# Spreading the side work of a mixture-of-experts kernel over more expert steps

## The chip, the cores and the metric

One core of a Trainium2 chip runs the whole program. The metric is the device time of one launch in microseconds (us). The engines are TensorE (PE; its weight loads are listed apart as PEld), VectorE (DVE), ScalarE (ACT), GpSimd (POOL) and SyncE (SP), which here only issues DMAs.

## The reference

```python
    def _L0_cond_ref(inputs, initial_state):
        rates = jax.nn.relu(inputs) * DT
        c = initial_state[:, None, :] + jnp.cumsum(rates, axis=1)
        fl = jnp.floor(c)
        prev = jnp.concatenate([jnp.floor(initial_state)[:, None, :], fl[:, :-1, :]], axis=1)
        return (fl - prev) / DT
...
        shared = jax.nn.silu(xf @ w1) * (xf @ w3) @ w2
        s = jax.nn.sigmoid((jnp.concatenate([xf, tf], axis=-1) @ router_W).astype(jnp.float32))
        sel_scores = s + router_bias
        _, topk_idx = jax.lax.top_k(sel_scores, K)
        s_sel = jnp.take_along_axis(s, topk_idx, axis=1)
        denom = s_sel.sum(axis=1, keepdims=True)
        gates = jnp.where(denom > 1e-09, s_sel / (denom + 1e-09), 1.0 / K).astype(x.dtype)
        combine = jnp.zeros((N, E), x.dtype).at[jnp.arange(N)[:, None], topk_idx].add(gates)
        h = jax.nn.gelu(jnp.einsum('nc,ech->enh', xf, W1e), approximate=False)
        y = jnp.einsum('enh,ehc->enc', h, W2e)
        routed = jnp.einsum('ne,enc->nc', combine, y)
        return ((shared + routed) / (N_SHARED + K)).reshape(Bb, Tt, C)
    x = x + _L0_cond_ref(x, cond_1024)
    x = x + _L1_cond_ref(x, cond_1024, ...)
```

x is 16 x 256 x 256, so 4096 tokens of 256 channels. Every token goes through a shared network of width 512, and through the two of eight experts (width 256) that the router picks; all in float32.

## The kernel before

The tokens are cut into 8 groups of 512, g = 0 to 7, and into 4 routing rounds of two groups, r = 0 to 3. A group is first put through its **front end**: relu (make_rates, ACT), running sum (L693, DVE), floors (round_up on ACT, then four kinds of DVE operations), which gives x1. PE then turns x1 into token rows (to_rows(g, half), L1232; ACT copies them to SBUF in copy_rows) and multiplies it by the router's weights (logits, L1220).

A **round of routing** follows for each two groups: keep_logits (DVE), scores (ACT, a sigmoid, which needs another activation table than Gelu), choose (DVE, the two best experts by one-hot), ranks (PE, L1241 to L1243, how many tokens stand ahead of each one), place (DVE, L798 to L816; its last operation writes slot_i, the row in x_slots for each token and choice). Then POOL **scatters** the round's rows to x_slots in HBM: 8 tiles of 128 tokens, two indirect DMAs each (L380), 16 in a round. tile_list (DVE) counts the filled tiles of 128 rows of each expert and writes the list of tiles that a stage may run.

PE runs the shared network for groups 0 to 3, then the **experts** in 36 steps of two tiles, then the shared network for groups 4 to 7, beside which POOL gathers the experts' results. The experts' steps are in 4 stages: stage 0 is steps 0 to 3, stage 1 is 4 to 11, stage 2 is 12 to 19, stage 3 is 20 to 35 (STAGE_END holds tiles, 8, 24, 40, 72). A stage may start when its round's list is made and all of its 16 scatters have landed: SP waits for both in load_tiles (L291), in order with its other work, and stage 3's first load also clears rows that pad the experts' last tiles (L282).

A step s on PE is: four transposes of the loaded rows (L1321), first products of the tiles of step s-1, four transposes of their Gelu output of step s-2 (L1371), second products of the tiles of step s-3, and then what experts_beside(s) names. Beside it ACT rounds (L636), applies Gelu (L641), rounds (L645) and copies y (L652), and DVE makes the low parts by one subtraction for each half step (L1117, L1125). ACT has an experts_beside(s) of its own. DVE draws its side work from a generator, stream(), whose yields are estimated times: after each subtraction beside(us) runs pieces of it until the given time is used up. EXPERT_FILL is that time.

SP's loop is store_y(s - 3), then load_tiles(s + 3). The rows are held in 4 buffers, so the loads run three steps ahead of PE.

Front ends, logits and routing of groups 6 and 7 and the last two rounds lie beside the experts' steps; those of the other groups mostly ahead of them. In a scatter, expert_step(s, late) holds each tile until a step: an early tile waits until PE's first products in step s are done, a late one until the second products in step s are done:

```python
        expert_step(5 * (r - 1) + t // 2, t % 2 == 1)
        pool.wait_ge(s_xev, 2 * g + 1 + t % TT // 2)
```

so that round 2 is held to steps 5 to 8 and round 3 to steps 10 to 13.

Of the kernel before, what the change touches and what calls it, by code (L numbers as in the profile page):

```python
# [11 lines left out]
def build_spiking_moe(nc, x_t, cond_t, router_w, router_b, w_all, out, x_slots, y_rows):  # L12
# [43 lines left out]
    with ctx:  # L56
# [287 lines left out]
        def _(pool):  # L344
# [17 lines left out]
            def expert_step(s, late):  # L362

                if late:
                    pool.wait_ge(s_edn, s - 2)
                else:
                    pool.wait_ge(s_eup, s)

            def scatter(r, first=0, end=RT):

                pool.wait_ge(s_slot, r + 1)
                for t in range(first, end):
                    g = (r * RT + t) // TT
                    if r < 2:
                        shared_step(2 + r, t)
                    else:
                        expert_step(5 * (r - 1) + t // 2, t % 2 == 1)
                    pool.wait_ge(s_xev, 2 * g + 1 + t % TT // 2)
                    for k in range(2):
                        nc.gpsimd.indirect_dma_start(  # L380
                            x_slots, bass.IndirectOffsetOnAxis(ap=slot_i[:, k, r * RT + t:r * RT + t + 1], axis=0),
                            base[:, rows_at(g) + t % TT, :], None).then_inc(s_scat[r], 16)
# [68 lines left out]
        def _(act_e):  # L451
            def make_rates(g, c):

                act_e.wait_ge(s_x[g % 4][c], 16 * (g // 4 + 1))
                after(act_e, s_scan[c], g)
                nc.scalar.activation(by_batch(rates[c])[:, :, 1:T + 1],
                                     x1k[g % 4][:, c, :].rearrange("p (b t) -> p b t", b=BG),
                                     ACT.Relu, scale=DT).then_inc(s_rate[c], 1)

            def round_up(g, c):  # L460

                act_e.wait_ge(s_cond, 16)
                act_e.wait_ge(s_scan[c], g + 1)
                after(act_e, s_spike[c], g)
                for b in range(BG):
                    nc.scalar.activation(by_batch(floors[c])[:, b, :], by_batch(sums[c])[:, b, :], ACT.Identity,
                                         bias=cond[:, c, BG * g + b:BG * g + b + 1]).then_inc(s_int[c], 1)
# [23 lines left out]
            def copy_rows(g, r):  # L491

                act_e.wait_ge(s_xt, 2 * g + r + 1)
                if g >= NS:
                    act_e.wait_ge(s_scat[(g - NS) // 2], 16 * 2 * RT)
                    act_e.wait_ge(s_base, 2 * (g - NS + 1))
                nc.scalar.activation(base[:, bass.ds(rows_at(g) + 2 * r, 2), :].rearrange("p t c -> p (t c)"),
                                     ps_t[:, :], ACT.Copy).then_inc(s_xev, 1)

            def scores(r):  # L500
                act_e.wait_ge(s_lsum, r + 1)
                nc.scalar.activation(score[:, r * RT:(r + 1) * RT, :], logit[:, :, :], ACT.Sigmoid).then_inc(s_score, 1)
# [97 lines left out]
            def experts_beside(s):  # L600

                if s == 0:
                    copy_rows(4, 0)
                elif s == 1:
                    copy_rows(4, 1)
                    round_up(6, 0)
                elif s == 2:
                    round_up(6, 1)
                    scores(2)
                elif s == 3:  # L610
                    copy_rows(5, 0)
                elif s == 4:
                    copy_rows(5, 1)
                    make_rates(7, 0)
                    make_rates(7, 1)
                elif s == 5:
                    round_up(7, 0)
                elif s == 6:
                    copy_rows(6, 0)
                    round_up(7, 1)  # L620
                elif s == 7:
                    copy_rows(6, 1)
                elif s == 8:
                    copy_rows(7, 0)
                    scores(3)
                elif s == 9:
                    copy_rows(7, 1)
                elif s == 24:
                    split(NS)
# [48 lines left out]
        def _(dve):  # L678
# [39 lines left out]
            def front_scans(g):  # L718
                for c in range(CC):
                    scan(g, c)  # L720
                    yield 1.33
# [284 lines left out]
            def stream():  # L1006

                yield from front_scans(1)
                yield from front_end(1, 0)
                yield from front_end(1, 1)  # L1010
                yield from front_scans(2)
                yield from front_end(2, 0)
                yield from front_end(2, 1)
                yield from keep_logits(0)
                yield from front_scans(3)
                yield from choose(0)
                yield from front_end(3, 0)
                yield from place(0)
                yield from front_end(3, 1)
                yield from front_scans(4)  # L1020
                yield from front_end(4, 0)
                yield from keep_logits(1)
                yield from front_end(4, 1)
                yield from choose(1)
                yield from place(1)
                yield from tile_list(0)
                yield from front_scans(5)
                yield from front_end(5, 0)
                yield from front_end(5, 1)
                yield from tile_list(1)  # L1030
                yield from front_scans(6)
                yield from keep_logits(2)
                yield from front_end(6, 0)
                yield from choose(2)
                yield from front_end(6, 1)
                yield from place(2)
                yield from front_scans(7)
                yield from front_end(7, 0)
                yield from front_end(7, 1)
                yield from tile_list(2)  # L1040
                yield from keep_logits(3)
                yield from choose(3)
                yield from place(3)
                yield from tile_list(3)
                yield from gates()
                yield from y_index()
# [6 lines left out]

            EXPERT_FILL = (1.1, 1.9)

            credit = [0.0]

# [54 lines left out]
            def experts():  # L1112
                for s in range(STEPS + 2):
                    if s < STEPS:
                        dve.wait_ge(s_exhi, s + 1)
                        after(dve, s_eup, s - 1)
                        nc.vector.tensor_tensor(xt_lo[s % 2].rearrange("p c s -> p (c s)"), ps_x[s % 2][:, :],  # L1117
                                                xt_hi[s % 2].rearrange("p c s -> p (c s)").bitcast(F32),
                                                ALU.subtract).then_inc(s_exlo, 1)
                    if s > 0:  # L1120
                        beside(EXPERT_FILL[s < 13])
                    if 2 <= s:
                        dve.wait_ge(s_ehhi, s - 1)
                        after(dve, s_edn, s - 3)
                        nc.vector.tensor_tensor(ht_lo[s % 2].rearrange("p c s -> p (c s)"), ps_h[s % 2][:, :],  # L1125
                                                ht_hi[s % 2].rearrange("p c s -> p (c s)").bitcast(F32),
                                                ALU.subtract).then_inc(s_ehlo, 1)
                    beside(EXPERT_FILL[s < 13])
                    if s == 24:
                        split_lo(NS)  # L1130

# [39 lines left out]
        def _(pe):  # L1171
# [153 lines left out]
            def experts_beside(s):  # L1325

                if s == 0:
                    to_rows(4, 0)
                    logits(4)
                elif s == 1:  # L1330
                    logits(5)
                    to_rows(4, 1)
                elif s == 3:
                    to_rows(5, 0)
                elif s == 4:
                    to_rows(5, 1)
                    ranks(2)
                elif s == 5:
                    to_rows(6, 0)
                    logits(6)  # L1340
                elif s == 6:
                    to_rows(6, 1)
                elif s == 7:
                    logits(7)
                    to_rows(7, 0)
                elif s == 8:
                    to_rows(7, 1)
                elif s == 9:
                    ranks(3)

            def experts():
# [85 lines left out]
```

## Time and profile before

| | us |
|---|---|
| median of 3 runs | 393.4 (391.86 to 393.86) |
| the profiled execution | 393.4 |
| its span | 391.6 |
| PE busy in the span | 321.7 (82%) |
| DVE, ACT, POOL busy | 239.0, 193.4, 151.6 |
| first expert step to the first step of stage 1 | 115.36 to 135.31 |
| first steps of stages 2 and 3 | 183.35 and 221.19 |

The span is what the profiler saw from the first to the last instruction, and the execution's own time is 1.8 us longer. A timeline row has the start, the time from its first start to its last end, the engine, line and operands, how many instructions it merges (x), and in brackets how long the engine had been idle and what ended that. Matmuls overlap, so the distance from one start to the next is what they cost.

### The profile page before, as it was taken

How to read it: one execution, taken by the hardware profiler on the slowest of the kernel's cores; microseconds unless marked ns; L12 is line 12 of the kernel's file. 1: busy time of each engine (PE TensorE's matmuls, PEld its weight loads, DVE VectorE, ACT ScalarE, POOL GpSimd, SP SyncE). 2: the span in 40 equal slices, each digit the busy share in tenths (PEclk: the TensorE clock that was granted, in tenths of full speed). 3: DMA queues.
4: the chain of work that ended last, by engine and by line, in shares of the span. 5: the costliest groups of instructions: out<-in, count | busy, mean ns of one | idle time of the engine just before them, and what ended most of it. 6: DMA issues, size and time to landing. Idle time of an engine off the chain costs nothing.

```text
span 391.6 us, 7282 instructions
## 1 busy us (share of the span) xinstructions
PE 321.7 (82%) x2140; PEld 295.6 (75%) x2140; DVE 239.0 (61%) x495; ACT 193.4 (49%) x320; POOL 151.6 (39%) x170
## 2 busy tenths in 40 slices
PE   0199999997969798879998499999999867896950
PEld 0078988885859798779998499999987746685850
DVE  4649869989686799478833033433323665567743
ACT  5747687675533966455565056665553212231310
POOL 2401102673787117706720000000004777777770
PEclk9998999998966999878999599999999989898975
DMA  7976154758754245434754424444322455445442
GB/s 243 300 210 151 46 130 108 213 133 244 131 175 153 83 135 177 167 117 155 234 180 135 156 87 149 144 141 125 121 80 75 134 152 153 148 151 154 142 138 74
DMA packets 38788, 58.19 MB, mean 149 GB/s; under 512 B 5216, under 2 KB 29792, under 8 KB 38752
## 3 DMA queue, kind: packets, MB, share of 16 engines
q1 hardware_dynamic: 29872, 30.98, 25.1%
q0 software_dynamic: 8880, 26.75, 24.6%
q8 instruction: 20, 0.33, 0.3%
q14 instruction: 16, 0.13, 0.1%
HBM read 33.59 MB, written 24.12 MB: 147 GB/s over the span
## 4 chain that ended last, share of the span: by engine, by line
PE 51%; POOL 11%; issue 10%; DMA 10%; DVE 7%; ACT 6%; SPq 3%; POOLq 0%; DVEq 0%; ACTq 0%
PE ps L1174 12%; PE ps L1175 12%; PE ps L1176 12%; POOL front L392 5%; PE ps_r L1220 4%; POOL xg L392 3%; PE ps L1321 3%; DMA w_lo<-w_all 2%; PE ps L1371 2%; PE ps_d L1321 2%; DMA base<-w_all 2%; PE ps_d L1371 2%; DMA xg<-y_rows,y_i 2%; POOL x_slots L380 1%; PE ps_t L1232 1%
## 5 line engine op out<-in xcount | busy, mean ns | idle before, releaser
L1174 PE MATMUL ps<-w_hi,parts 128*128 x288 | 89.4, 311 | 0.5 <-ACT works L652 0.4
L380 POOL DMA_INDIRECT x_slots<-base,slot_i x64 | 68.8, 1075 | 47.3 <-issue 29.3
L1175 PE MATMUL ps<-w_hi,parts 128*128 x288 | 83.2, 289 | 0.0
L1176 PE MATMUL ps<-w_lo,parts 128*128 x288 | 83.0, 288 | 0.0
L392 POOL DMA_INDIRECT xg<-y_rows,y_i x28 | 28.3, 1010 | 107.6 <-issue 107.3
L1174 PE MATMUL ps<-x_hi,w_hi 128*128 128x512 f32 x128 | 54.9, 429 | 10.3 <-DMA w_lo<-w_all 5.6
L1174 PEld LDWEIGHTS ps<-w_hi,parts 128*128 128x128 f32 x288 | 57.7, 200 | 1.0 <-issue 1.0
L1175 PEld LDWEIGHTS ps<-w_hi,parts 128*128 128x128 f32 x288 | 57.4, 199 | 0.0
L1176 PEld LDWEIGHTS ps<-w_lo,parts 128*128 128x128 f32 x288 | 56.9, 198 | 0.0
L1175 PE MATMUL ps<-x_hi,w_lo 128*128 128x512 f32 x128 | 53.5, 418 | 0.0
L1176 PE MATMUL ps<-x_lo,w_hi 128*128 128x512 f32 x128 | 53.4, 418 | 0.0
L1174 PE MATMUL ps_d<-w_hi,parts 128*128 128x256 f32 x128 | 38.3, 299 | 15.6 <-DVE parts L1079 15.6
L512 ACT ACTIVATE parts<-works 128x512 fp32r<-128x512 f32 x32 | 20.2, 630 | 50.8 <-DVE works L1072 50.1
L392 POOL DMA_INDIRECT front<-y_rows,y_i x36 | 36.9, 1025 | 11.0 <-issue 10.1
L1174 PEld LDWEIGHTS ps<-x_hi,w_hi 128*128 128x128 f32 x128 | 26.5, 207 | 16.9 <-issue 6.0
L1174 PEld LDWEIGHTS ps_d<-w_hi,parts 128*128 128x128 f32 x128 | 25.6, 200 | 17.9 <-ACT parts L512 14.7
L1176 PE MATMUL ps_d<-w_lo,parts 128*128 128x256 f32 x128 | 37.4, 292 | 0.0
L1175 PE MATMUL ps_d<-w_hi,parts 128*128 128x256 f32 x128 | 37.3, 292 | 0.0
L1072 DVE TENSOR_TENSOR works<-works,ps 128x512 f32<-128x512 f32 x32 | 21.8, 682 | 22.7 <-ACT works L507 22.7
L652 ACT ACTIVATE works<-ps 128x512 f32<-128x512 f32 x36 | 21.5, 598 | 27.7 <-PE ps L1176 27.7
L507 ACT ACTIVATE works<-ps 128x512 f32<-128x512 f32 x32 | 18.9, 592 | 32.9 <-PE ps L1176 32.8
L641 ACT ACTIVATE works<-ps 128x512 f32<-128x512 f32 x36 | 21.5, 598 | 27.5 <-PE ps L1176 27.4
(133 smaller groups left out, 625.8 us busy)
## 6 DMA issues: line engine op xcount, KB each, us to landing
xg<-x_slots SPq DMA_DIRECT2D x72, 128.0 KB, 2.2
y_rows<-works SPq DMA_DIRECT2D x36, 256.0 KB, 2.2
w_lo<-w_all POOLq DMA_DIRECT2D x11, 512.0 KB, 7.2
x<-x_t SPq DMA_DIRECT2D x16, 256.0 KB, 4.0
xg<-w_all POOLq DMA_DIRECT2D x8, 512.0 KB, 7.9
out<-base SPq DMA_DIRECT2D x16, 256.0 KB, 2.4
base<-w_all SPq DMA_DIRECT2D x3, 512.0 KB, 7.2
x_slots<-zeros SPq DMA_DIRECT2D x1, 1024.0 KB, 19.4
```

Of the source, the lines that this page charges most:

```text
L380: nc.gpsimd.indirect_dma_start(x_slots, bass.IndirectOffsetOnAxis(ap=slot_i[:, k, r * RT + t:r * RT + t + 1], axis=0), base[:, rows_at(g) ...
L392: nc.gpsimd.indirect_dma_start(yv[par][:, 2 * t + k, :], None, y_rows, bass.IndirectOffsetOnAxis(ap=y_i[:, k, 2 * u + t:2 * u + t + 1], ax ...
L507: nc.scalar.activation(act[:, b % 2, :], ps[2 * (b % 2)][:, :], ACT.Silu).then_inc(s_act, 1)
L512: nc.scalar.activation(hid_hi[:, b, :], hid[:, b % 2, :], ACT.Copy).then_inc(s_hhi, 1)
L641: nc.scalar.activation(gelu[:, (s - 1) % 2, :], ps[1][:, :], ACT.Gelu).then_inc(s_ege, 1)
L652: nc.scalar.activation(y_sb[:, (s - 3) % 2, :], ps[3][:, :], ACT.Copy).then_inc(s_ey, 1)
L1072: nc.vector.tensor_tensor(hid[:, b % 2, :], act[:, b % 2, :], ps[2 * (b % 2) + 1][:, :], ALU.mult).then_inc(s_hid, 1)
L1174: nc.tensor.matmul(out, x_hi, w_hi, start=start, stop=False, skip_group_check=True)
L1175: nc.tensor.matmul(out, x_lo, w_hi, start=False, stop=False, skip_group_check=True)
L1176: return nc.tensor.matmul(out, x_hi, w_lo, start=False, stop=stop, skip_group_check=True)
L1220: last = nc.tensor.matmul(ps_r[:, at + t * E:at + (t + 1) * E], x1k[g % 4][:, c, t * P:(t + 1) * P], rw[:, c, :], start=(c == 0), stop=(c ...
L1321: last = nc.tensor.transpose(ps_x[s % 2][:, c * 2 * P + u * P:c * 2 * P + (u + 1) * P], xg[:, s % XR, u, c * P:(c + 1) * P], ident[:, :])
```

## The change

The same instructions run, in another order. In both experts_beside functions the side work of groups 6 and 7 is moved to later steps: to_rows and logits of group 6 from steps 5 and 6 to 8 and 9, those of group 7 from steps 7 and 8 to 14 to 16, ranks(2) from step 4 to 7, ranks(3) from step 9 to 16. The DVE fill is 1.1 at every half step, where it was 1.9 in steps 0 to 12; tile_list(2) stands ahead of group 7's front end in the stream. The scatters of round 2 are held to steps 8 to 11, those of round 3 to steps 16 to 19.

```diff
-                        expert_step(5 * (r - 1) + t // 2, t % 2 == 1)
+                        expert_step(STAGE_END[r - 1] // 2 - 4 + t // 2, t % 2 == 1)
...
                 elif s == 1:
                     copy_rows(4, 1)
-                    round_up(6, 0)
-                elif s == 2:
-                    round_up(6, 1)
-                    scores(2)
                 elif s == 3:
                     copy_rows(5, 0)
+                    round_up(6, 0)
                 elif s == 4:
                     copy_rows(5, 1)
+                    round_up(6, 1)
+                elif s == 5:
+                    scores(2)
+                elif s == 6:
                     make_rates(7, 0)
                     make_rates(7, 1)
...
+                elif s == 14:
+                    scores(3)
+                elif s == 16:
                     copy_rows(7, 0)
-                    scores(3)
-                elif s == 9:
+                elif s == 17:
                     copy_rows(7, 1)
...
                 yield from place(2)
+                yield from tile_list(2)
                 yield from front_scans(7)
                 yield from front_end(7, 0)
                 yield from front_end(7, 1)
-                yield from tile_list(2)
...
-            EXPERT_FILL = (1.1, 1.9)
...
-                        beside(EXPERT_FILL[s < 13])
+                        beside(1.1)
...
                 elif s == 4:
                     to_rows(5, 1)
+                elif s == 7:
                     ranks(2)
-                elif s == 5:
+                elif s == 8:
                     to_rows(6, 0)
                     logits(6)
-                elif s == 6:
+                elif s == 9:
                     to_rows(6, 1)
-                elif s == 7:
+                elif s == 14:
                     logits(7)
+                elif s == 15:
                     to_rows(7, 0)
-                elif s == 8:
+                elif s == 16:
                     to_rows(7, 1)
-                elif s == 9:
                     ranks(3)
```

DVE, where round 2's slots are made. Before, from the second subtraction of step 4 (L1125) to slot_i, in step 5:

```order
L1125 TENSOR_TENSOR parts<-ps,parts 128x512
L709 TENSOR_TENSOR front<-front 128x2x256
L715 SCALAR_TENSOR_TENSOR x_2<-front,x_2 128x512
L798 TENSOR_TENSOR slot_e<-ps_r,first_e 128x64
L1117 TENSOR_TENSOR parts<-ps_d,parts 128x512
L804 TENSOR_SCALAR n_i<-ps_r 128x8
L809 TENSOR_TENSOR hot_s<-hot,slot_e 128x64 x2
L813 TENSOR_REDUCE slot_f<-hot_s 128x2x8
L816 CAST slot_i<-slot_f 128x2x8
```

With the change (its lines are three higher there, one higher at the subtractions), the same place is in step 8, between and behind the step's two subtractions (L1118 and L1126):

```order
L718 SCALAR_TENSOR_TENSOR x_2<-front,x_2 128x512
L1118 TENSOR_TENSOR parts<-ps,parts 128x512
L801 TENSOR_TENSOR slot_e<-ps_r,first_e 128x64
L807 TENSOR_SCALAR n_i<-ps_r 128x8
L812 TENSOR_TENSOR hot_s<-hot,slot_e 128x64
L1126 TENSOR_TENSOR parts<-ps,parts 128x512
L812 TENSOR_TENSOR hot_s<-hot,slot_e 128x64
L816 TENSOR_REDUCE slot_f<-hot_s 128x2x8
L819 CAST slot_i<-slot_f 128x2x8
```

slot_i has moved from behind the first subtraction of step 5 to behind the second of step 8.

PE, where ranks(3) stands. Before, at the end of step 9, ahead of step 10's transposes:

```order
L1176 MATMUL ps<-w_lo,parts 128x256
L1241 MATMUL ps_r<-member,earlier 128x64
L1242 MATMUL ps_r<-prefix,mask 128x64
L1243 MATMUL ps_r<-prefix,mask 128x8
L1299 TENSOR_LOAD exp_i
L1299 ISA x8
L1321 MATMUL ps<-ident,xg 128x128 x4
```

With the change, at the end of step 16, behind to_rows(7, 1):

```order
L1177 MATMUL ps<-w_lo,parts 128x256
L1233 MATMUL ps_t<-ident,x_3 128x128 x4
L1242 MATMUL ps_r<-member,earlier 128x64
L1243 MATMUL ps_r<-prefix,mask 128x64
L1244 MATMUL ps_r<-prefix,mask 128x8
L1322 MATMUL ps_d<-ident,xg 128x128 x4
```

ranks(3) is seven steps later and directly follows the last rows of group 7. On DVE the first operation that reads it (slot_e) stands between the two subtractions of step 16, and slot_i right behind the second.

## Rows read from the trace of the kernel before

**Rows 1.** PE's timeline, steps 4 to 21 (start, us, engine, line, operation, idle before)
```profile
135.31 0.66 PE L1321 MATMUL ps<-ident,xg 128*128 128x128 f32 x4 [2.15 <-DMA xg<-x_slots]
...
139.03 0.60 PE L1232 MATMUL ps_t<-ident,x 128*128 128x128 f32 x4
140.00 0.43 PE L1241 MATMUL ps_r<-member,earlier 128*128 128x64 f32 x2 [0.38 <-DVE prefix L788]
...
140.69 0.64 PE L1321 MATMUL ps_d<-ident,xg 128*128 128x128 f32 x4
...
144.39 0.60 PE L1232 MATMUL ps_t<-ident,x 128*128 128x128 f32 x4
144.83 1.85 PE L1220 MATMUL ps_r<-rw,x 128*128 128x8 f32 x16
146.53 0.63 PE L1321 MATMUL ps<-ident,xg 128*128 128x128 f32 x4
...
151.70 0.63 PE L1232 MATMUL ps_t<-ident,x 128*128 128x128 f32 x4 [1.27 <-ACT base L497]
...
183.35 0.63 PE L1321 MATMUL ps<-ident,xg 128*128 128x128 f32 x4
...
199.28 0.63 PE L1321 MATMUL ps<-ident,xg 128*128 128x128 f32 x4
...
206.81 0.63 PE L1321 MATMUL ps<-ident,xg 128*128 128x128 f32 x4
...
221.19 1.12 PE L1321 MATMUL ps<-ident,xg 128*128 128x128 f32 x4 [6.83 <-DMA xg<-x_slots]
...
227.50 0.60 PE L1321 MATMUL ps_d<-ident,xg 128*128 128x128 f32 x4
```

**Rows 2.** POOL's timeline, last scatter of round 1, and rounds 2 and 3
```profile
127.90 0.97 POOL L380 DMA_INDIRECT x_slots<-base,slot_i  x1 [0.30 <-issue]
145.37 1.71 POOL L380 DMA_INDIRECT x_slots<-base,slot_i  x1 [16.50 <-DVE slot_i L816]
...
151.99 0.97 POOL L380 DMA_INDIRECT x_slots<-base,slot_i  x1 [0.30 <-issue]
...
166.49 0.97 POOL L380 DMA_INDIRECT x_slots<-base,slot_i  x1 [0.30 <-issue]
177.50 0.96 POOL L380 DMA_INDIRECT x_slots<-base,slot_i  x1 [10.04 <-issue]
...
197.44 0.97 POOL L380 DMA_INDIRECT x_slots<-base,slot_i  x1 [0.30 <-issue]
```

**Rows 3.** SP's waits for a scatter round, by line: first and last end
```profile
L291 SPq EVENT_SEMAPHORE  x2: 17/17/17, 130.9 to 170.9; - x2
```

**Rows 4.** SP's timeline, store_y(14), ahead of stage 3
```profile
207.49 0.38 SPq L307 DMA_DIRECT2D y_rows<-works  x1
```

**Rows 5.** ACT's timeline around scores(3)
```profile
165.39 1.28 ACT L502 ACT_TABLE_LOAD   x1
...
168.74 0.60 ACT L641 ACTIVATE works<-ps 128x512 f32<-128x512 f32 x1
```

**Rows 6.** DVE's timeline, place(3), and a second subtraction in step 16
```profile
172.07 0.23 DVE L798 TENSOR_TENSOR slot_e<-ps_r,first_e 128x64 f32<-128x64 f32 x1 [0.34 <-PE ps_r L1243]
...
172.33 0.46 DVE L809 TENSOR_TENSOR hot_s<-hot,slot_e 128x64 f32<-128x64 f32 x2
...
173.14 0.17 DVE L816 CAST slot_i<-slot_f 128x16 int32<-128x16 f32 x1
...
202.44 0.69 DVE L1125 TENSOR_TENSOR parts<-ps,parts 128x512 fp32r<-128x512 f32 x1 [1.17 <-ACT parts L645]
```

**Rows 7.** Busy time by stage, step 20 (PE, PEld, DVE, ACT, POOL, clock, DMA, GB/s)
```profile
221.20:227.50 6.30, 6.30 (x32) 6.30 (x33) 1.38 (x2) 1.80 (x3) 0.00 (x0) 0.56 0.40 127
```

**Rows 8.** The chain of waits ahead of stage 0
```profile
105.85 4.68 DMA x_slots<-base,slot_i
...
115.36 1.12 PE ps L1321 x4
```

More of the change, by code:

```diff
@@ L605, in experts_beside @@
                     copy_rows(4, 1)
-                    round_up(6, 0)
-                elif s == 2:
-                    round_up(6, 1)
-                    scores(2)
                 elif s == 3:
                     copy_rows(5, 0)
+                    round_up(6, 0)
                 elif s == 4:
                     copy_rows(5, 1)
+                    round_up(6, 1)
+                elif s == 5:
+                    scores(2)
+                elif s == 6:
                     make_rates(7, 0)
                     make_rates(7, 1)
-                elif s == 5:
+                elif s == 9:
+                    copy_rows(6, 0)
+                elif s == 10:
+                    copy_rows(6, 1)
+                elif s == 11:
                     round_up(7, 0)
-                elif s == 6:
-                    copy_rows(6, 0)
+                elif s == 12:
                     round_up(7, 1)
-                elif s == 7:
-                    copy_rows(6, 1)
-                elif s == 8:
+                elif s == 14:
+                    scores(3)
+                elif s == 16:
                     copy_rows(7, 0)
-                    scores(3)
-                elif s == 9:
+                elif s == 17:
                     copy_rows(7, 1)
@@ L1127, in experts @@
                                                 ALU.subtract).then_inc(s_ehlo, 1)
-                    beside(EXPERT_FILL[s < 13])
+                    beside(1.1)
                     if s == 24:
@@ L1330, in experts_beside @@
                 elif s == 1:
+                    to_rows(4, 1)
                     logits(5)
-                    to_rows(4, 1)
                 elif s == 3:
@@ L1336, in experts_beside @@
                     to_rows(5, 1)
+                elif s == 7:
                     ranks(2)
-                elif s == 5:
+                elif s == 8:
                     to_rows(6, 0)
                     logits(6)
-                elif s == 6:
+                elif s == 9:
                     to_rows(6, 1)
-                elif s == 7:
+                elif s == 14:
                     logits(7)
+                elif s == 15:
                     to_rows(7, 0)
-                elif s == 8:
+                elif s == 16:
                     to_rows(7, 1)
-                elif s == 9:
                     ranks(3)
```

## The prediction

> **What bounds the kernel now.** I read the timeline of TensorE (PE) first, from the first expert step to the last, because PE is the engine that never rests long there. An expert step s begins with the four L1321 transposes; I number the steps by them. The reader is to see the distance between step starts, and what stands between them [rows 1]. Steps 16 to 18 hold nothing but expert work: 199.28 to 206.81 is two steps, 3.77 us each. From step 4 (135.31) to step 12 (183.35) the eight steps take 48.04 us, 17.9 more than 8 x 3.77. Part of the surplus is PE work that the change moves but keeps: a to_rows is 0.44 (144.39 to 144.83), a logits 1.70 (144.83 to 146.53), a ranks 0.69 (140.00 to 140.69). The rest is waiting and steps run at the lower clock.
>
> Then the timeline of POOL, for the scatters. A round is 16 indirect DMAs, and POOL issues one about every 1.3 us whatever the pacing waits say: 145.37 to 166.49 is 15 intervals (21.12), 177.50 to 197.44 is 15 more (19.94), mean 20.5 [rows 2]. That is 5.4 clean steps for one round. A stage of experts can't begin before its round has landed, since load_tiles waits for all 16.
>
> Then SP, which carries that wait. Its wait for the round (L291) ended at 130.9 and 170.9 [rows 3]. The first belongs to stage 1: last issue 127.90 [rows 2], landed 130.9, PE's step 4 at 135.31 [rows 1]. So **from the last scatter issue to the stage's first step is 7.41 us**: 3.0 landing, the rest SP's register loads, the tile's DMA and its landing. Stage 2 doesn't wait: its round was landed by 170.9 and step 12 came at 183.35. Stage 3 waits too, for something else: SP passes store_y(14) at 207.49 [rows 4], then has the pads to clear in its own order, and PE starts step 20 at 221.19, 13.7 later and after 6.83 idle. Its round was issued by 197.44, over 20 us earlier. Today the scatters bind neither stage 2 nor stage 3, and have about 9 and 16 us to spare: 183.35 - 7.41 - 166.49 = 9.5, 221.19 - 7.41 - 197.44 = 16.3.
>
> **The change, part by part.** The work set is the same; only the step at which each piece stands, and the steps at which scatters may start, move.
>
> Steps 0 to 3: side work of groups 4 and 5 stays; step 4 is bound by round 1, which is not touched. tile_list(1) ends after the third VectorE (DVE) step block rather than between the second and third, some 5 us later, still ahead of the 130.9 at which the round lands. Cost 0, step 4 at 135.31.
>
> Steps 4 to 8, with less side work: step 4 ends at 139.03 + 0.44, so step 5 at 139.5 (before 140.69; ranks(2) no longer stands there). Three clean steps (11.3), and ranks(2) at the end of step 7 (0.69) with its prefix long made. One new wait: scores(2) now stands at the end of ScalarE's (ACT) step 5, and its sigmoid brings two table loads. ACT gets there about 4.5 after the step's start (PE's last product at 3.8, then the copy of y), and from the first load to the end of the next Gelu is 3.95 (165.39 to 169.34, [rows 5]): 8.5. PE wants that Gelu done for its products in step 7, 7.9 after the start of step 5. I charge PE 0.6 (bounds 0, if ACT is early, and 2.6, both loads in full). Step 8 starts at 139.5 + 11.3 + 0.69 + 0.6 = **152.1**.
>
> Round 2 of the scatter: its first DMA needs slot_i. In the new order the last ops of place(2) stand behind the second DVE subtraction (L1125) of step 8. That subtraction starts 3.16 after its step (202.44 against 199.28) and takes 0.69; the second hot_s, slot_f and slot_i behind it take 0.75 (172.56 to 173.31, halving the x2 row) [rows 6]. Slots at 156.7, the first issue 0.3 later [rows 2]: **157.0**, against 145.37 before. The new pacing, steps 8 to 11, would allow it from the first products of step 8, about 154, so it isn't what binds; POOL's own rate is. Last issue 157.0 + 20.5 = 177.5, and 7.41 more gives **step 12 at 184.9**. PE's steps 8 to 11 need 4 x 3.77 + 1.70 + 2 x 0.44 + 1.27 (to_rows(6,1) right behind copy_rows(6,0), the row at 151.70) = 18.9, so PE is through at 171.0 and stands still for 14 us. All of the gain is given back: 184.9 against 183.35, +1.6.
>
> SP stands in that wait from its iteration 9 on, with store_y(7) and store_y(8) queued behind it. ACT needs them only for the copy of tile 9, in step 12, so this costs nothing further.
>
> Steps 12 to 16: PE restarts at the lower clock, as in step 20 (221.19 to 227.50 is 6.31, granted clock 0.56, nearer 1.2 than 2.4 GHz [rows 7]). Then 3.77, 3.77 + 1.70 (logits(7)), 3.77 + 0.44: step 16 at 184.9 + 6.31 + 3.77 + 5.47 + 4.21 = **204.7**; before it was 199.28.
>
> Round 3: ranks(3) now stands at the very end of PE's step 16, behind to_rows(7,1), which itself waits 1.27 for copy_rows(7,0): 3.77 + 1.27 + 0.44 = 5.5 after the step's start. DVE reaches place(3) before that (behind the first subtraction of step 16) and waits. With ranks 0.87 later on DVE's side, the four ops up to slot_f 1.05 [rows 6], the subtraction 0.69 and slot_i, slots are ready 8.2 after the step's start, first issue 0.3 later: 213.2. Before, round 3 began at 177.50. Last issue 233.7, **step 20 at 241.1**. PE would be ready at 204.7 + 17.5 = 222.2 and idles 19 us. The pads no longer matter: they would be cleared by about 225. Step 20 slips by 241.1 - 221.19 = **19.9**.
>
> Behind step 20 nothing moves: the step after the restart is slow in both, gates and y_index are done by step 22 and needed after step 35. The smaller DVE fill (1.1 for 1.9) is hidden: a step has two subtractions (1.4) and 2.2 of fill, in 3.77.
>
> Sum: the profiled execution took 393.4 us (span 391.6, 1.8 around it), which is also the median of the runs. 393.4 + 19.9 = 413.3, taken as **413**.
>
> For the landing at a stage's start the trace has 127.90 to 130.9, 3.0 us. The Trainium skill, page DMA: Bandwidth & Descriptors, section Anatomy of one DMA — SWDGE (gpsimd) path, fits a DMA from GpSimd as 2.0 us plus bytes / 436e3, an estimated 2.3 us for 128 KB. By it both stages would start 0.7 earlier and the sum would be 411.9; the measured row decides, so I keep 413.
>
> **Rivals.**
> Faster, the change does what its shape suggests: rounds 2 and 3 fit beside the steps. Then step 12 follows step 11 at 171.0 instead of 183.35, the restart cost is gone, and step 18 comes six steps later, at 171.0 + 6 x 3.77 + 1.70 + 0.44 + 2.4 = 198.2; the SP chain behind store_y(14) (0.7 after step 18, then 13.7 to PE) sets step 20 at 212.6, 8.6 earlier: **385**. It decides by round 2's last issue: that must lie before 171.0 - 7.4 = 163.6, with slots at 156.7 and 20 us of issuing. Nothing supports it. Chance 0.03.
> Only round 2 binds: step 12 as forecast, but round 3 is hidden behind the pads' chain. Step 18 at 204.7 + 6.2 + 3.8 = 214.7, step 20 at 229.1, +7.9: **401**. It needs round 3's last issue by 221.7, 12 us earlier than my sum. Chance 0.05.
> Slow issues: the first scatter of round 2 took 1.71 us instead of 0.97 [rows 2], beside a busy DVE; the first four of that round took 1.65 from one to the next, by (151.99 - 145.37) / 4. If all go so, a round takes 24.8 and the two add 4.3 each: **422**. Against it: the 15 intervals of round 3 average 1.33, and 151.99 to 166.49 is 11 intervals at 1.32. Chance 0.10. The Trainium skill, page SBUF — State Buffer, section Who interferes with whom, says that VectorE and GpSimd share a port pair, held for a whole instruction, so one blocks the other. By it the late rounds, beside less DVE work, would issue no slower than before, which leaves my sum where it is and speaks against 422.
> A later chain: stage 0's last issue at 105.85 needed 4.68 to land and 9.5 to PE's 115.36 [rows 8], beside weight loads that are over by now. At both stages this adds 4.2: **417**, inside the forecast's range.
>
> **How the numbers follow.** Forecast 413, own range 408 to 418: low with 19.1 per round (every interval 1.275) and no 0.6 wait, high with the later chain; chance 0.82. Fast 0.03, one round only 0.05, slow issues 0.10. The range takes in part of the last: 406 to 420. A measurement of this kernel tells about 0.5% (2 us) from no change. Faster 0.03, same 0.01, slower 0.96.
>
> **What would show it.** Right: PE idle 12 to 16 us before step 12 and 16 to 22 us before step 20, both ended by the DMA of xg; POOL in two runs of 16 issues with 0.30 gaps, starting near 157 and 213; the first released by slot_i. Steps 5 to 8 at about 3.8 each. Wrong: step 12 before 180, or an idle before step 20 that is ended by the pads (SP's L294 last). If round 2 starts later than 159, the ACT wait in step 5 was underestimated; if PE's restart step takes less than 5 us, 2 us of the sum are gone.

## The result, and the profile after

| | kernel before | kernel with the change |
|---|---|---|
| median of 3 timed runs | 393.4 us (391.86 to 393.86) | 413.01 us (412.75 to 413.07) |
| profiled execution, its own time | 393.4 us | 410.6 us |
| its span | 391.6 us | 408.6 us |

The ratio is 1.0506, with a 95% interval of 1.0461 to 1.0552: slower by about 19.6 us. The profiled execution is 2.4 us below the median of the timed runs, so what follows explains 17.2 us (410.6 - 393.4) of the difference row by row. Run again in a later session beside the kernel before, the same changed kernel gave 1.0418 (1.0351 to 1.0486). Medians here and below are over all timed runs; the ratios leave out the slower state that some runs of a kernel fall into.

The page of the changed kernel: the span, three lines of the slices (tenths of 40 equal slices, 10.2 us each; PEclk is TensorE's granted clock), then two groups by line (busy, mean ns | idle before them, and what ended most of it).

```profile
span 408.6 us, 7282 instructions
...
PE   0299999979689898709986069999999869796960
...
POOL 2301112763874005720027500000001777777770
PEclk9998999998959999957999559999999997898975
...
L380 POOL DMA_INDIRECT x_slots<-base,slot_i x64 | 68.4, 1069 | 82.2 <-DVE slot_i L819 61.8
...
L1322 PE MATMUL ps<-ident,xg 128*128 128x128 f32 x72 | 12.7, 305 | 33.0 <-DMA xg<-x_slots 31.3
```

The reader is to see the two 0 slices of PE in the middle, with clock digits of 5 and 7, and of 5 and 5, in them and in the slices right behind. Under them the two groups say it as sums: POOL stood 61.8 us until slot_i was there, and the first transposes of a step stood 31.3 us until a tile of xg had landed.

PE's timeline (start, duration, engine, line, operation, and in brackets the idle time ahead of it). The transposes are L1322 now; the rows answer to [rows 1].

```profile
134.15 0.66 PE L1322 MATMUL ps<-ident,xg 128*128 128x128 f32 x4 [1.04 <-DMA xg<-x_slots]
...
147.04 0.38 PE L1175 MATMUL ps<-w_hi,parts 128*128 x1 [0.72 <-ACT works L644]
...
151.08 0.63 PE L1322 MATMUL ps<-ident,xg 128*128 128x128 f32 x4
...
183.01 1.11 PE L1322 MATMUL ps<-ident,xg 128*128 128x128 f32 x4 [11.74 <-DMA xg<-x_slots]
...
202.93 0.60 PE L1322 MATMUL ps<-ident,xg 128*128 128x128 f32 x4
...
208.06 0.63 PE L1233 MATMUL ps_t<-ident,x 128*128 128x128 f32 x4 [1.27 <-ACT base L497]
...
238.40 1.11 PE L1322 MATMUL ps<-ident,xg 128*128 128x128 f32 x4 [17.26 <-DMA xg<-x_slots]
```

These are steps 4, 8, 12, 16 and 20, with the two small waits that the prediction named. Step 8 comes at 151.08 where it came at 159.01, 8 us sooner: 1.2 of that is the earlier step 4, and 6.8 is what the lighter steps saved (16.93 from step 4, where it was 23.70). Step 12 comes at 183.01, against 183.35 before: nothing of it is left. Step 20 comes at 238.40, against 221.19.

POOL's timeline, first and last scatter of rounds 2 and 3, and one slow issue in the middle; it answers to [rows 2].

```profile
155.91 0.97 POOL L380 DMA_INDIRECT x_slots<-base,slot_i  x1 [27.40 <-DVE slot_i L819]
...
170.10 1.77 POOL L380 DMA_INDIRECT x_slots<-base,slot_i  x1 [0.30 <-issue]
...
175.99 0.97 POOL L380 DMA_INDIRECT x_slots<-base,slot_i  x1 [0.30 <-issue]
...
211.31 0.97 POOL L380 DMA_INDIRECT x_slots<-base,slot_i  x1 [34.35 <-DVE slot_i L819]
...
231.50 0.96 POOL L380 DMA_INDIRECT x_slots<-base,slot_i  x1 [0.31 <-issue]
```

Round 2 starts 10.5 us later than before (145.37) and round 3 starts 33.8 us later (177.50). Both are released by slot_i, and they last 20.08 and 20.19 us, where they lasted 21.12 and 19.94.

DVE's timeline, where those slots are made, answers to [rows 6]:

```profile
155.46 0.17 DVE L819 CAST slot_i<-slot_f 128x16 int32<-128x16 f32 x1
...
209.29 0.22 DVE L801 TENSOR_TENSOR slot_e<-ps_r,first_e 128x64 f32<-128x64 f32 x1 [4.20 <-PE ps_r L1244]
...
210.87 0.16 DVE L819 CAST slot_i<-slot_f 128x16 int32<-128x16 f32 x1
```

In step 16 DVE stood 4.20 us for ranks(3), then needed 1.7 us more until slot_i was written (209.29 to 211.03). SP's side, its wait for a round by line, then its timeline, answers to [rows 3, 4]:

```profile
L291 SPq EVENT_SEMAPHORE  x2: 17/17/17, 130.0 to 178.4; - x2
```

```profile
213.62 0.38 SPq L307 DMA_DIRECT2D y_rows<-works  x1
...
216.74 5.66 SPq L282 DMA_DIRECT2D x_slots<-zeros  x8
...
235.44 0.92 SPq L301 DMA_DIRECT2D xg<-x_slots  x2
```

Stage 1 waited for its round until 130.0 and stage 2 until 178.4, 2.4 us after round 2's last issue. The pads were out by 222.4 (216.74 + 5.66), yet the loads of step 20 went only at 235.44: the pads, which set step 20 before, don't set it now. What SP waited for instead stands in its waits (us in total, times, longest), and then in the chain of work that ended last. L269 is the load of the row addresses that stands right behind the waits:

```profile
SPq L269 <- DMA x_slots<-base,slot_i: 9.9, 1, 9.9
```

```profile
231.50 2.40 DMA x_slots<-base,slot_i
...
233.92 0.30 SPq L269
```

SP stood 9.9 us until the last scatter of round 3, issued at 231.50, had landed.

Busy time by stretch (PE, PEld, DVE, ACT, POOL, then clock, DMA share, GB/s), the two restarts, answers to [rows 7]:

```profile
183.01:189.51 6.50, 6.50 (x33) 6.50 (x33) 3.07 (x5) 1.79 (x3) 0.00 (x0) 0.54 0.41 123
...
238.40:244.55 6.15, 6.15 (x33) 6.15 (x33) 2.78 (x4) 1.79 (x3) 0.00 (x0) 0.58 0.43 131
```

Behind step 20 lies as much as before: 408.6 - 238.40 = 170.2, against 391.6 - 221.19 = 170.4. So the whole difference arose ahead of it.

### The profile page after: what moved, and what is told of

Its sections match the earlier page's. It is cut to its first block, busy times and chain, and to the rows that moved or that the text cites. A ratio compares the mean times of both kernels' runs of the same rounds, so it can differ in the third digit from the quotient of the medians.

```text
span 408.6 us, 7282 instructions
## 1 busy us (share of the span) xinstructions
PE 320.4 (78%) x2140; PEld 294.8 (72%) x2140; DVE 238.5 (58%) x495; ACT 193.2 (47%) x320; POOL 151.1 (37%) x170
## 4 chain that ended last, share of the span: by engine, by line
PE 30%; POOL 11%; issue 6%; DMA 5%; DVE 2%; ACT 1%; SPq 1%; POOLq 0%; DVEq 0%; ACTq 0%
PE ps L1175 8%; PE ps L1176 7%; PE ps L1177 7%; POOL front L392 5%; POOL xg L392 3%; POOL x_slots L380 3%; PE ps L1322 2%; PE ps L1373 1%; DMA xg<-y_rows,y_i 1%; PE ps_d L1322 1%; DMA x_slots<-base,slot_i 1%; PE ps_d L1373 1%; DMA xg<-x_slots 1%; DVE base L1004 1%; DMA front<-y_rows,y_i 1%
## 5 line engine op out<-in xcount | busy, mean ns | idle before, releaser
L380 POOL DMA_INDIRECT x_slots<-base,slot_i x64 | 68.4, 1069 | 82.2 <-DVE slot_i L819 61.8
L1175 PE MATMUL ps<-x_hi,w_hi 128*128 128x512 f32 x128 | 55.2, 431 | 10.2 <-DMA w_lo<-w_all 5.2
L1175 PEld LDWEIGHTS ps<-w_hi,parts 128*128 128x128 f32 x288 | 57.0, 198 | 1.9 <-issue 1.9
L1176 PEld LDWEIGHTS ps<-w_hi,parts 128*128 128x128 f32 x288 | 56.9, 197 | 0.0
L1175 PE MATMUL ps_d<-w_hi,parts 128*128 128x256 f32 x128 | 38.7, 303 | 14.4 <-DVE parts L1080 14.4
L1175 PEld LDWEIGHTS ps<-x_hi,w_hi 128*128 128x128 f32 x128 | 26.6, 208 | 16.8 <-issue 5.6
L1322 PE MATMUL ps<-ident,xg 128*128 128x128 f32 x72 | 12.7, 305 | 33.0 <-DMA xg<-x_slots 31.3
L1118 DVE TENSOR_TENSOR parts<-ps,parts 128x512 fp32r<-128x512 f32 x18 | 12.4, 688 | 44.9 <-ACT parts L639 44.7
L1175 PEld LDWEIGHTS ps_d<-w_hi,parts 128*128 128x128 f32 x128 | 26.0, 203 | 16.5 <-ACT parts L512 13.8
L507 ACT ACTIVATE works<-ps 128x512 f32<-128x512 f32 x32 | 18.9, 592 | 34.3 <-PE ps L1177 34.2
L655 ACT ACTIVATE works<-ps 128x512 f32<-128x512 f32 x36 | 21.5, 598 | 27.3 <-PE ps L1177 27.3
```

Of the source, the lines that this page charges most:

```text
L380: nc.gpsimd.indirect_dma_start(x_slots, bass.IndirectOffsetOnAxis(ap=slot_i[:, k, r * RT + t:r * RT + t + 1], axis=0), base[:, rows_at(g) ...
L507: nc.scalar.activation(act[:, b % 2, :], ps[2 * (b % 2)][:, :], ACT.Silu).then_inc(s_act, 1)
L655: nc.scalar.activation(y_sb[:, (s - 3) % 2, :], ps[3][:, :], ACT.Copy).then_inc(s_ey, 1)
L1175: nc.tensor.matmul(out, x_hi, w_hi, start=start, stop=False, skip_group_check=True)
L1176: nc.tensor.matmul(out, x_lo, w_hi, start=False, stop=False, skip_group_check=True)
L1322: last = nc.tensor.transpose(ps_x[s % 2][:, c * 2 * P + u * P:c * 2 * P + (u + 1) * P], xg[:, s % XR, u, c * P:(c + 1) * P], ident[:, :])
```

## The experiments

The theory: each late stage starts some 27 us (16 issues, then the landing and the load) after its slots, the slots are late because ranks and place moved, and so the rounds bind. The first rival: the moved pacing wait (the first hunk of the change) binds. The second: POOL's rate is not on the path. "Before" is the kernel before, run in the same session: 393.06, 393.5, 393.09 and 391.07 us in the four sessions. The distance between the starts of steps 4 and 20 is the reading that the start of a run disturbs least: 85.88 us before, 104.25 with the change.

### Which of the two causes binds

The changed kernel with the old pacing:

```diff
-                        expert_step(STAGE_END[r - 1] // 2 - 4 + t // 2, t % 2 == 1)
+                        expert_step(5 * (r - 1) + t // 2, t % 2 == 1)
```

> The changed kernel with the old holding steps of the scatters (rounds 2 and 3 held to steps 5 to 8 and 10 to 13), all else as changed. Theory (slots bind): both rounds are released by slot_i, in steps 8 and 16, so the holding steps never act and the time stays at 413 (411 to 414). Rival (the new holding steps bind): both rounds start earlier, and the time falls towards 393 to 400.

Measured: 410.42 us, ratio 1.0357 (1.022 to 1.0494). POOL's timeline, the first issues of rounds 2 and 3:

```profile
156.13 0.96 POOL L380 DMA_INDIRECT x_slots<-base,slot_i  x1 [27.40 <-DVE slot_i L819]
...
211.33 0.97 POOL L380 DMA_INDIRECT x_slots<-base,slot_i  x1 [34.04 <-DVE slot_i L819]
```

The rounds start where they did with the change, within 0.2 us, and step 4 to step 20 is 103.87. The pacing wait does nothing there. Then the same line alone, in the kernel before:

```diff
-                        expert_step(5 * (r - 1) + t // 2, t % 2 == 1)
+                        expert_step(STAGE_END[r - 1] // 2 - 4 + t // 2, t % 2 == 1)
```

> The kernel before with the new holding steps alone (8 to 11 and 16 to 19). Slots are made as early as before. Theory (a stage's start is its round's first issue plus 20 us of issuing plus 7 us): round 2 starts with step 8's first products, near 162, step 12 comes near 190, round 3 starts near 209.5 and step 20 comes near 236.6: 409 (405 to 412). Rival (scatters are off the path, the moved side work alone costs): 393.

Measured: 410.65 us, ratio 1.043 (1.0323 to 1.0537). POOL's timeline, then PE's:

```profile
164.12 0.97 POOL L380 DMA_INDIRECT x_slots<-base,slot_i  x1 [34.59 <-issue]
...
176.61 1.12 POOL L380 DMA_INDIRECT x_slots<-base,slot_i  x1 [2.60 <-PE ps L1176]
...
212.59 0.97 POOL L380 DMA_INDIRECT x_slots<-base,slot_i  x1 [25.41 <-issue]
```

```profile
192.97 1.12 PE L1321 MATMUL ps<-ident,xg 128*128 128x128 f32 x4 [11.14 <-DMA xg<-x_slots]
...
238.59 1.11 PE L1321 MATMUL ps<-ident,xg 128*128 128x128 f32 x4 [13.55 <-DMA xg<-x_slots]
```

Here the slots are as early as in the kernel before, and PE's steps hold the rounds instead. Step 20 comes at 238.59, against 238.40 with the whole change. So the change has two causes of about the same size (102.35 us from step 4 to step 20 with the pacing alone, 103.87 with the moved side work alone), and they don't add: either one alone costs all of it within the noise, and undoing the pacing alone gives nothing back. The first rival is wrong for the changed kernel and right for this half of it. Since each suffices, "what the pacing costs" has no single answer.

### Is POOL's issuing on the path?

The same fills behind every tile of rounds 2 and 3 (8 tiles each), in both kernels:

```diff
+                    if r >= 2:
+                        pool.wait_ge(s_cl, 1)
+                        for _ in range(3):
+                            after(pool, s_spent, spent[0])
+                            spent[0] += 1
+                            nc.gpsimd.memset(cond_rw[:, :, :, :].rearrange("p c b e -> p (c b e)"),
+                                             0.0).then_inc(s_spent, 1)
```

> The changed kernel with three small fills of a free tile on GpSimd behind each tile of rounds 2 and 3, an estimated 1.3 us per tile, so some 9 us per round before its last issue. Theory: both stage starts move in full, step 12 by 9 and step 20 by 18: about 431 (427 to 436). Rival (PE waits for SP's lists and pads, not for the issuing): 413.

> The same fills in the kernel before. Theory: round 2 had about 9.5 us to spare and round 3 16, so nearly nothing: 393 to 396. Rival (issuing is already on the path): 402 to 411.

Measured: with the change 424.85 us (421.99 to 427.26), 14.4 above the 410.42 of the changed kernel with the old pacing, in the same session, and 16.5 above the changed kernel's 408.31 of a later one; in the kernel before 393.84 us over 10 runs, ratio 1.0051 (1.0003 to 1.0098). POOL's timeline in the slowed changed kernel, round 2, and PE's at step 20:

```profile
159.36 0.97 POOL L383 DMA_INDIRECT x_slots<-base,slot_i  x1 [30.02 <-DVE slot_i L829]
...
161.60 1.06 POOL L391 MEMSET cond_rw<- 128x256 f32 x3
...
187.06 0.97 POOL L383 DMA_INDIRECT x_slots<-base,slot_i  x1 [0.30 <-issue]
```

```profile
256.38 1.11 PE L1332 MATMUL ps<-ident,xg 128*128 128x128 f32 x4 [25.26 <-DMA xg<-x_slots]
```

From first to last issue a round takes 27.70 us there, and the next 28.03: 15.5 more for the two. Steps 8 to 20 take 14.6 us more than in the changed kernel. In the kernel before the same work on the same engine costs some 2 us, barely above nothing: its step 20 came at 221.50, 6.81 after idling, as in [rows 1]. POOL's issuing is on the path in the one and beside it in the other, and the second rival falls. The size was missed: 424.85 is below my 427 to 436. Between a round's first and last issue stand 7 groups of fills. I had put a group at 1.3, some 9 us a round; it costs 1.18 (1.06, and 0.12 of gap), which is 8.3. Of that 0.6 and 0.4 came back, since no issue was stretched to 1.77 this time. And I had started from 413, where the changed kernel's later median is 408.31.

### Round 3 alone

Round 2 early again, round 3 as late as in the change:

```diff
                 elif s == 6:
                     copy_rows(6, 1)
-                elif s == 7:
-                    logits(7)
...
+                elif s == 14:
+                    logits(7)
+                elif s == 15:
+                    to_rows(7, 0)
+                elif s == 16:
+                    to_rows(7, 1)
                     ranks(3)
```

> Round 2 as early as in the kernel before (slots in step 5), round 3 as late as in the changed kernel (logits and rows of group 7 in steps 14 to 16, ranks(3) at the end of step 16); pads where they were. Theory (each round sets its own stage, and the two delays add): step 12 near 173, step 16 near 190.5, first issue of round 3 8.5 later, step 20 near 226: 398 (395 to 401), 5 more than before, 15 less than the changed kernel, that part being round 2's. Rival (round 2's delay alone costs, since the pads hide round 3): 385 or less.

Measured: 397.52 us over 10 runs, ratio 1.012 (1.0077 to 1.0164), inside the expectation. PE's timeline at steps 12 and 20:

```profile
174.25 0.81 PE L1323 MATMUL ps<-ident,xg 128*128 128x128 f32 x4 [2.41 <-DMA xg<-x_slots]
...
228.34 1.12 PE L1323 MATMUL ps<-ident,xg 128*128 128x128 f32 x4 [17.18 <-DMA xg<-x_slots]
```

The idle before step 20 is the same 17.2 us as with the whole change, but it starts 10 us earlier, because steps 4 to 12 now keep their gain. So of the slowdown some 4.4 us by the medians (6.0 by the profiles, from step 4 to step 20) come from round 3 alone, and the rest from round 2's lateness, which eats the gain of the lighter steps. Step 12 waited 2.41 us for xg here too, 7.62 behind round 2's last issue (166.63): even with its slots in step 5, round 2 binds stage 2 once the steps ahead of it are this light.

### What bound stage 3 before, and a faster kernel

The kernel before, the pads cleared in two halves behind the loads of SP's iterations 12 and 14:

```diff
-            def clear_pads():
-                sp.wait_ge(s_const, CONSTS)
-                for a in range(0, E, 4):
...
+            def clear_pads(a):
+                sp.wait_ge(s_list, STAGES)
...
-                    if n == STAGES - 1:
-                        clear_pads()
...
+                if s in PAD_STEPS:
+                    clear_pads(4 * PAD_STEPS.index(s))
```

> The kernel before; SP clears the pads in two halves, behind its loads of iterations 12 and 14, instead of ahead of stage 3's first load. Theory (in the kernel before the 13.7 us from store_y(14) to step 20 bind, and round 3 has 16 us to spare): step 20 follows step 19 at 214.3, and the slow restart of 2.5 goes too: 384 (382 to 387). Rival (round 3 or the list is next in line): 390 or more.

Measured: 384.84 us, ratio 0.9772 (0.9712 to 0.9832). SP's timeline, then PE's:

```profile
192.41 1.95 SPq L282 DMA_DIRECT2D x_slots<-zeros  x4
...
200.74 1.93 SPq L282 DMA_DIRECT2D x_slots<-zeros  x4
```

```profile
215.59 0.63 PE L1321 MATMUL ps<-ident,xg 128*128 128x128 f32 x4
```

No idle stands before step 20 any more, and the step takes 3.69 (to 219.28) instead of 6.31. From step 4 it comes 5.5 us sooner; with the 2.6 of the restart that is 8.1 of the measured 8.7. The reading of [rows 4] is confirmed: the pads' place in SP's order bound stage 3.

Then the change's idea, as far as the rounds allow: group 7's work spread to steps 8 to 10 instead of 14 to 16, without moving round 2; alone, and with the early pads.

```diff
-                elif s == 7:
-                    logits(7)
-                    to_rows(7, 0)
                 elif s == 8:
-                    to_rows(7, 1)
+                    to_rows(7, 0)
+                    logits(7)
                 elif s == 9:
+                    to_rows(7, 1)
+                elif s == 10:
                     ranks(3)
```

> The same spread with the pads where they were. Theory: step 12 near 174, but SP's chain of 13.7 us behind store_y(14) sets step 20, near 211: 383 to 385, 8 to 10 less than before. Rival: nothing, 393.

> The pads as in the run before, and the side work spread, but only as far as slots allow: slots of round 2 stay in step 5, those of round 3 are made at the end of step 10; to_rows and logits of group 7 in steps 8 and 9, each copy in the step of its to_rows, fill 1.9, then 1.6 from step 6, 1.1 from step 12. Theory (spreading pays as long as each round's slots come 27 us ahead of its stage): step 12 near 174, step 20 near 204, 375 (372 to 380). Rival (spreading the work gains nothing on PE, since its sum is the same): 384, as with the pads alone.

Measured: alone 389.03 us, ratio 0.983 (0.9726 to 0.9934); with the early pads 381.93 us, ratio 0.9699 (0.964 to 0.9759). Both are slower than I expected, by 4 to 6 us and 2 to 10 us. PE's timeline with both shows why:

```profile
170.10 0.38 PE L1173 MATMUL ps<-w_hi,parts 128*128 x1 [1.74 <-DVE parts L1124]
...
173.06 0.43 PE L1240 MATMUL ps_r<-member,earlier 128*128 128x64 f32 x2 [1.33 <-DVE prefix L787]
...
178.60 0.63 PE L1320 MATMUL ps<-ident,xg 128*128 128x128 f32 x4 [0.95 <-DVE parts L1116]
...
210.73 0.63 PE L1320 MATMUL ps<-ident,xg 128*128 128x128 f32 x4 [0.55 <-issue]
```

DVE is the late one: PE waits 4.0 us for it in steps 10 to 12. That its side work takes longer than the fill table reckons is my reading of this. Three variants tried to get the time back: less fill over more steps, with the pads a step later; then ranks(3) a step later still; then the first of these with the pads two steps earlier:

```diff
-PAD_STEPS = (13, 15)
+PAD_STEPS = (14, 16)
...
-            EXPERT_FILL = (1.1, 1.9, 1.6)
+            EXPERT_FILL = (1.1, 1.9, 1.4)
```

> As the spread with the early pads, but with a fill of 1.4 in place of 1.6 from step 6, so that round 3's slots come about one step later (in step 11). Theory: round 3 starts near 175, lands near 198, still ahead of step 20: the same time, within 2 us. Rival (the last step of slack is gone): 4 us more.

```diff
-            EXPERT_FILL = (1.1, 1.9, 1.4)
+            EXPERT_FILL = (1.1, 1.9, 1.25)
...
-                elif s == 10:
+                elif s == 11:
```

> The spread with early pads, fill 1.25 from step 6, ranks(3) in step 11 and scores(3) in step 10. PE's wait for the prefix in step 10 (3.28 with fill 1.4, 1.33 with 1.6) goes; slots of round 3 come in step 12, near 178. Theory: it lands near 201 and doesn't bind; step 20 near 206: 377 to 380, 2 to 4 less than the best spread. Rival (round 3 becomes the bound, 178.3 + 20.1 + 7.0 = 205.4 or later): 381 or more.

```diff
-PAD_STEPS = (14, 16)
+PAD_STEPS = (12, 14)
```

> The spread with fill 1.4 and the pads' halves in SP's iterations 12 and 14 instead of 14 and 16. In the earlier run the second half (198.01 to 201.15) stood right ahead of stage 3's first load, and PE idled 2.75 before step 20, though round 3's last issue was at 194.04. Theory (SP's order bound step 20 there): the idle goes to under 1 and the slow restart with it: 377 to 380, 2 to 4 less. Rival (the landing of round 3 bound it): 381 to 382, as before.

Measured: 381.56 us (ratio 0.9704, 0.9627 to 0.9782), 382.86 us (0.971, 0.9636 to 0.9783) and 380.59 us (0.9733, 0.9682 to 0.9784). None differs from the first beyond the intervals. PE's timeline of the first of the three:

```profile
168.46 0.43 PE L1240 MATMUL ps_r<-member,earlier 128*128 128x64 f32 x2 [3.28 <-DVE prefix L787]
...
207.24 1.11 PE L1320 MATMUL ps<-ident,xg 128*128 128x128 f32 x4 [2.75 <-DMA xg<-x_slots]
```

The wait moved from three places to one, and the pads' second half now stood right ahead of the loads of step 20. Ranks a step later only moved the waits to step 11 (1.72 and 1.32 us), and step 20 waited again, 2.97 us: the pads' second half was out by 205.69, its loads went at 208.73, and round 3's last issue stood close ahead (200.37). The 377 to 380 expected of it was missed. With the pads two steps earlier step 20 no longer waits, but step 16 does:

```profile
197.38 0.66 PE L1320 MATMUL ps<-ident,xg 128*128 128x128 f32 x4 [1.49 <-DMA xg<-x_slots]
```

Whether that last step gains anything isn't shown. The four kernels with the spread and the early pads beat both kernels, by about 3% against the one before; the spread alone gives 1.7%, with an interval from 0.7% to 2.7%.

### The changed kernel once more

> The changed kernel once more, beside the others on this chip. By its first profile 411 to 413; a reference for the run with the old holding steps.

Measured: 408.31 us (405.2 to 411.15), ratio 1.0418 (1.0351 to 1.0486). Steps 4 to 20 took 102.41 us there. The same two idle times stood in it, 11.52 and 17.24 us. What differs from the first profile is mostly when step 4 starts (131.54) and how long the restart steps take (5.0 and 5.4).

## Why the prediction came out as it did

The forecast was 413.0 us, the median 413.01. That it met so closely is partly chance. In the profile the sum was too high: 19.9 us predicted for step 20, 17.2 measured, and it is the timed runs, 2.4 above the profiled execution, that close the gap. By the later session the change costs only 15.2 us of median (408.31 - 393.09), or 16.4 by the ratio. The low end of the range doesn't follow from its terms either: 19.1 a round and no wait of 0.6 make 409.9, not 408.

The mechanism held. Both late rounds were released by slot_i, stage 2 and stage 3 both waited for the DMA of xg, and the gain of steps 4 to 11 was given back at step 12. One sign was missed narrowly: the idle before step 12 was to be 12 to 16 us and was 11.74. Step by step, and where the terms were off:

- **Step 4**: predicted unchanged at 135.31, came at 134.15. This was the largest single miss, 1.2 us. Round 1 was held to be untouched, but its last issue came 0.35 sooner (127.55) and its landing took 2.45, not 3.0. The other runs show that this start varies by itself, from 131.54 to 137.56, so the term has an uncertainty that the sum gave it no room for.
- **Steps 4 to 8**: predicted 16.8, measured 16.93. The wait for the table loads in step 5 was put at 0.6 and measured 0.72, between bounds of 0 and 2.6.
- **First issue of round 2**: predicted 4.9 after step 8's start, measured 4.83.
- **15 intervals**: predicted 20.5, measured 20.08 and 20.19. The prediction took the mean of the two rounds of before, 21.12 and 19.94. The first of them had two issues stretched to 1.71 and 1.42, each of the new rounds had one over 1.4.
- **Last issue to step**: predicted 7.41, measured 7.02 and 6.90. It rested on one row. The landing was 2.4, not 3.0. The Trainium skill, page DMA: Bandwidth & Descriptors, section Anatomy of one DMA — SWDGE (gpsimd) path, fits 2.0 us plus bytes / 436e3, an estimated 2.3 for these 128 KB; the rows of the changed kernel (2.45, 2.41 and 2.40) agree with it better than the one row of before (3.0) on which I kept 7.41.
- **Idle before step 12 and 20**: predicted 14 and 19, measured 11.74 and 17.26, the sum of these misses, and 1.02 us of idle ahead of step 10 that I hadn't foreseen.
- **Restart**: predicted 6.31, measured 6.50 and 6.15, at clocks of 0.54 and 0.58. Steps 12 to 16: predicted 19.8, measured 19.92.
- **First issue of round 3**: predicted 8.2 + 0.3 after step 16's start, measured 8.4, with the 1.27 wait as forecast.
- **Behind step 20**: predicted unchanged, measured 0.2 less.

Of the rivals, the faster one needed round 2 issued by 163.6, and it was issued by 175.99. The one in which round 3 hides behind the pads fell by the loads at 235.44. The slow issues did not come, though one issue in each late round was stretched. A later chain did not come at all: both were shorter. On the pacing wait the prediction said that it isn't what binds round 2. The first experiment bears that out for the changed kernel, but the prediction didn't see that the pacing alone would cost as much.

## What to carry to other kernels

Before work that feeds a slow serial producer is spread out, reckon backwards from the consumer: here the slots must be there 27 us (20 of issuing, 7 of landing and load) before a stage's first step, and slots made so late that PE idled 11.74 us before step 12 returned every microsecond that the lighter steps had won. Undoing one of two sufficient causes shows nothing, so test each both ways, taken out of the new kernel and put alone into the old. And ask of an in-order queue what stands ahead of the critical load: moving the eight DMAs on SP that clear the pads gave 8.7 us of median, and the spreading alone 4.5, though their intervals overlap.

## What was not expected of the hardware

- **Stretched issues.** Most scatter issues take 0.97 us on POOL, some 1.1 to 1.8. The five over 1.4 us in rounds 2 and 3 of the kernel before and of the changed one all run beside one DVE operation of 1.2 us with two inputs in SBUF, and end 0.8 us after that operation. At 170.10 the issue ends at 171.87, and DVE had this:

```profile
169.87 1.22 DVE L696 TENSOR_TENSOR_SCAN front<-mask,front 128x514 f32<-128x514 f32 x1
```

  The operation ends at 171.09, 0.78 before. In [rows 2] the issue of 145.37 lasts to 147.08, and the scan that ran beside it (145.08, 1.22) ended at 146.30: 0.78 again. At 221.77 it is 0.85, behind an operation of 1024 columns. A DVE operation of one input did not do this: TENSOR_REDUCE ran 1.21 us from 191.56 in the kernel before, and the issue of 192.34 took 0.97. The Trainium skill, page SBUF — State Buffer, section Who interferes with whom, has a VectorE instruction with two SBUF inputs contend with a GpSimd instruction that reads SBUF, which fits. The same section reports a probe in which tensor_tensor did not stall a DMA from GpSimd; the TENSOR_TENSOR of 1024 columns (1.21 us, L902) beside the issue of 221.77, which took 1.79, speaks against that here. No run took such an operation away, so it is a reading, not a test.
- **The restart costs no more after a longer idle.** A step at full clock takes 3.7 (215.59 to 219.28 without an idle). After 6.8, 11.7 and 17.3 us of idle the clock in the next step was 0.56, 0.54 and 0.58, and the step took 6.31, 6.50 and 6.15 us. It varies between runs: when the changed kernel ran again, it took 5.00 and 5.41 at 0.72 and 0.66, after 11.52 and 17.24, and in the slowed changed kernel 5.38 after 25.26 (256.38 to 261.76). An idle of that length before a stage costs itself and 1.3 to 2.8 us more.
- **Small dependent DVE operations** follow each other at 0.256 us, though each is listed with 0.22 (164.02, 164.28, 164.53 in the kernel with wider spread). That this is why the spread steps ran late wasn't tested.
- **The wait at stage 1 varies with the first steps.** In five of the experiments PE idled 6.0 to 6.2 us before step 4, in the others 1.5 to 2.1 or no time that the row shows, with the same code ahead of it. From step 0 to step 2 took 6.9 to 7.3 us in those five and 9.9 to 12.6 in the others; what made the first steps slower in these stays open.
